# An order of its own for the start of the scan stage of a fused vision, state-space and feed-forward kernel

## The edit

The first unit's setup and its 16 steps get lists of their own, ONE, TWO and START. Each entry is a chain part and the unit it belongs to. ONE holds INNER of unit 0 mixed with NORMS of unit 1; TWO holds the rest of both; START places CONV and INNER of unit 1, NORMS of unit 2, NORMS of unit 3 and CONV of unit 2 in the steps of unit 0. CONV of unit 1 and NORMS of unit 2 are no longer in the setup. Two waits of TensorE follow the new order. ScalarE's common table is loaded by hand once in TWO and once in START.

```diff
--- before.py
+++ after.py
@@ -1078,6 +1078,31 @@
         OFFSET["k_res"] = OFFSET["k_yn"] = 2
         assert TAPS == 4 and NS == len(BETWEEN)
         assert sorted(NORMS + CONV + INNER + POST + ("tables",)) == sorted(c for cs in BETWEEN for c in cs)
+        ONE = (("load", 1), ("n_sq", 1), ("su3", 0), ("dt", 0), ("cvd", 0), ("dbc", 0), ("dbc_cp", 0), ("spill", 0),
+               ("n_var", 1), ("sd_exp", 0), ("n_rs", 1), ("n_norm", 1), ("sd_err", 0), ("sd_ln", 0), ("sd_cor", 0),
+               ("xz2", 0), ("txt", 1), ("n_txt", 1), ("n_bias", 1), ("sd3", 0), ("k_center", 1), ("k_sq", 1), ("du", 0))
+        TWO = (("k_var", 1), ("k_rs", 1), ("k_norm", 1), ("k_rs2", 1), ("k_yn", 1), ("z_tanh", 0), ("tables", 0),
+               ("z_half", 0), ("z_gate", 0), ("k_res", 1))
+        START = ((("load", 2), ("n_sq", 2), ("xz0", 1), ("cv0", 1)),
+                 (("xz1", 1), ("cv1", 1)),
+                 (("n_var", 2), ("su_exp", 1), ("n_rs", 2), ("su_ln", 1), ("su_err", 1)),
+                 (("n_norm", 2), ("su_cor", 1), ("txt", 2), ("n_txt", 2), ("n_bias", 2)),
+                 (("su3", 1), ("k_center", 2), ("k_sq", 2)),
+                 (("k_var", 2), ("k_rs", 2), ("k_norm", 2), ("k_rs2", 2)),
+                 (("k_yn", 2), ("k_res", 2), ("load", 3), ("n_sq", 3)),
+                 (("dt", 1), ("cvd", 1)),
+                 (("dbc", 1), ("dbc_cp", 1), ("spill", 1), ("n_var", 3), ("n_rs", 3)),
+                 (("xz2", 1), ("sd_exp", 1)),
+                 (("n_norm", 3), ("sd_err", 1), ("sd_ln", 1), ("z_tanh", 1), ("tables", 0)),
+                 (("sd_cor", 1), ("txt", 3), ("n_txt", 3), ("n_bias", 3), ("z_half", 1), ("z_gate", 1), ("sd3", 1)),
+                 (("du", 1), ("xz0", 2), ("cv0", 2)),
+                 (("k_center", 3), ("xz1", 2), ("cv1", 2)),
+                 (("k_sq", 3), ("k_var", 3), ("su_exp", 2)),
+                 (("su_ln", 2), ("k_rs", 3), ("su_err", 2), ("su_cor", 2), ("k_rs2", 3), ("k_norm", 3)))
+        assert sorted(ONE + TWO) == sorted([(c, 1) for c in NORMS] + [(c, 0) for c in INNER] + [("tables", 0)])
+        assert sorted(c for cs in START for c in cs) == sorted(
+            [(c, 1) for c in CONV] + [(c, 2) for c in NORMS] + [(c, 1) for c in INNER] + [("tables", 0)] +
+            [(c, 3) for c in NORMS if OFFSET[c] == 3] + [(c, 2) for c in CONV])
         AHEAD, SPREAD_B, SPREAD_C = 2, 5, 3
         LAP = 7 if (PAIRS - 2) % 7 == 0 else 1
         SOFT = {"su": 0, "sd": 1}
@@ -1086,7 +1111,7 @@
 
             return not isinstance(u[0], int) or 2 * u[0] + u[1] + d < UNITS
 
-        def ticks3(norms, conv, inner, post):
+        def ticks3(norms, conv, inner, post, between=None):
 
             on = {3: norms, 2: conv, 1: inner, -1: post}
             for n in range(NS):
@@ -1098,6 +1123,10 @@
                         yield name, 1, n + far - NS
                 if n > 0 or post:
                     yield ("sum", 0, n - 1) if n > 0 else ("sum", -1, NS - 1)
+                if between:
+                    for c, d in between[n]:
+                        yield c, d, 0
+                    continue
                 for c in BETWEEN[n]:
                     if c == "tables":
                         if inner or post:
@@ -1109,16 +1138,15 @@
 
             first, last = (0, 0, 0), (PAIRS - 1, 1, PAIRS - 1)
             run(first, ((c, 0, 0) for c in NORMS + CONV))
-            run(first, ((c, 1, 0) for c in NORMS))
-            run(first, ((c, 0, 0) for c in INNER))
-            run(first, ((c, 1, 0) for c in CONV))
-            run(first, ((c, 2, 0) for c in NORMS if OFFSET[c] == 3))
+            run(first, ((c, d, 0) for c, d in ONE))
             run(first, (("spread_b", 0, n) for n in range(RING)))
             run(first, (("spread_c", 0, n) for n in range(SPREAD_C)))
             run(first, (("ahead", 0, n) for n in range(AHEAD)))
             run(first, (("spread_b", 0, n) for n in range(RING, SPREAD_B)))
+            run(first, ((c, d, 0) for c, d in TWO[:3]))
             run(first, (("decay", 0, 0),))
-            run(first, ticks3(norms=True, conv=True, inner=True, post=False))
+            run(first, ((c, d, 0) for c, d in TWO[3:]))
+            run(first, ticks3(norms=True, conv=True, inner=True, post=False, between=START))
             with eng.Fori(0, (PAIRS - 2) // LAP) as it:
                 at_block()
                 for j in range(LAP):
@@ -1308,8 +1336,10 @@
                 def chain(name, u):
                     par = u[1]
                     if name == "n_var":
-                        if isinstance(u[0], int) and 2 * u[0] + u[1] < 3:
+                        if isinstance(u[0], int) and 2 * u[0] + u[1] in (0, 2):
                             done(pe, "xz_out", shift(u, -1), 1)
+                        elif isinstance(u[0], int) and 2 * u[0] + u[1] == 1:
+                            done(pe, "dt_out", shift(u, -1), 1)
                         else:
                             done(pe, "dt_out", shift(u, -2), 1)
                         done(pe, "n_squared", u)
@@ -1345,7 +1375,7 @@
                     elif name == "dt":
                         done(pe, "su_out", u)
                         done(pe, "f_rstd", shift(u, -2))
-                        if real(u, 1):
+                        if real(u, 1) and not (isinstance(u[0], int) and 2 * u[0] + u[1] == 0):
                             done(pe, "g_normed", shift(u, 1))
                         for k in range(2):
                             pe.matmul(ps[:, 5 + 2 * k, 0:S2], wdt_f, uu[:, par, k, :], start=True, stop=True).then_inc(sems["dt_mm"], 1)
```

## What the kernel has to compute

```python
h = jnp.concatenate([tokens(x), txt], axis=1)              # 64 x 229 x 128
h = h + mamba(_layernorm(h, axis=-1), ...)
h = h + ffn(_layernorm(h, axis=-1), W1, b1, W2, b2)        # tril(W) over features, exact gelu between

def mamba(x, ...):
    xn = layernorm(x) * ln_g + ln_b
    xin, z = jnp.split(xn @ W_proj, 2, axis=-1)
    def direction(u):
        u = softplus(causal_depthwise_conv(u, conv_w) + conv_b)          # 4 taps
        dt, B, C = split(u @ W_x)                                        # 32, 16, 16
        delta = softplus(dt @ W_dt + b_dt)
        h_s = exp(delta * A) * h_(s-1) + delta * B * u                   # scan over 229 tokens, 16 states
        return einsum("sbdn,bsn->bsd", h_s, C) + u * D
    x1, x2 = direction(xin), flip(direction(flip(xin)))
    return x1 * silu(z) + x2 * silu(z) + x
```

## Baseline

| what | value |
|---|---|
| median of 3 runs | 5240.63 us (5232.13 to 5243.64) |
| the profiled execution's own time | 5238.44 us |
| its span | 5236.7 us, 109508 instructions |
| VectorE busy over the span | 4222.8 us (81%) |
| TensorE busy over the span | 4593.2 us (88%) |
| ScalarE, GpSimd busy | 3597.4 us (69%), 1873.5 us (36%) |
| first scan of the first unit starts | 3333.80 us |
| VectorE, 3275 to 3295 us | 2.86 of 20.00 us busy |
| VectorE, 3435 to 3495 us | 56.41 of 60.00 us busy |

### One profiled run, no edit

One profiled execution on the slowest core, in us unless ns is written; L12 is line 12 of the kernel. 1 busy time (PEld: TensorE's weight loads), 2 busy tenths in 40 slices (PEclk: granted clock), 3 DMA queues, 4 the chain that ended last, 5 costly groups with the idle time before them and its releaser, 6 DMA issues. The chain is left out here.

```text
span 5236.7 us, 109508 instructions
## 1 busy us (share of the span) xinstructions
PE 4593.2 (88%) x30645; PEld 2840.0 (54%) x30645; DVE 4222.8 (81%) x10008; ACT 3597.4 (69%) x6866; POOL 1873.5 (36%) x1093
## 2 busy tenths in 40 slices
PE   8899999899999899999999997688888878788886
PEld 8766666566666566666666664233333333333332
DVE  3378878778788677887787884599999999999997
ACT  2267777677777677777677775677767767767664
POOL 3211111011011011110110110677877777777775
PEclk9899999999999899999999998799999999999999
DMA  7243344333444344443334441577778777777776
GB/s 250 63 61 52 51 55 56 53 52 51 55 56 56 48 52 55 56 55 47 53 51 54 56 56 22 171 262 260 263 262 264 260 251 260 267 260 260 258 261 216
DMA packets 387203, 692.21 MB, mean 132 GB/s; under 512 B 49755, under 2 KB 253188, under 8 KB 384260
## 3 DMA queue, kind: packets, MB, share of 16 engines
q1 hardware_dynamic: 386948, 689.39, 52.9%
HBM read 523.03 MB, written 11.26 MB: 102 GB/s over the span
## 5 line engine op out<-in xcount | busy, mean ns | idle before, releaser
L1272 POOL TENSOR_TENSOR arena<-arena 128x916 f32<-128x916 f32 x512 | 1085.0, 2141 | 167.0 <-DVE ps L1601 117.1
L1601 DVE TENSOR_TENSOR_SCAN ps<-ps,arena 128x458 f32<-128x458 f32 x1024 | 1080.9, 1100 | 51.0 <-POOL arena L1272 30.4
L940 DVE TENSOR_REDUCE arena<-ps 128x2 f32<-128x394 f32 (+1 forms) x2048 | 1056.8, 556 | 59.5 <-PE ps L729 52.3
L625 POOL TENSOR_SCALAR arena<-arena 128x788 bf16<-128x788 f32 x128 | 108.8, 850 | 2602.4 <-DVE arena L915 2602.4
L835 ACT ACTIVATE arena<-ps 128x394 f32<-128x394 f32 (+1 forms) x2048 | 901.0, 492 | 118.8 <-PE ps L750 105.9
L1523 ACT ACTIVATE ps<-arena 128x456 f32<-128x456 f32 x1024 | 644.3, 642 | 445.6 <-DVE ps L1601 445.1
L748 PE MATMUL ps<-arena 96*128 96x197 bf16 (+1 forms) x4096 | 805.5, 252 | 51.5 <-DVE arena L955 35.1
L750 PE MATMUL ps<-arena 128*128 128x197 bf16 (+1 forms) x4096 | 801.0, 250 | 0.0
L1399 PE MATMUL ps<-arena,ident 128*128 128x458 f32 x1024 | 529.8, 600 | 218.8 <-DVE arena L1610 216.6
L1610 DVE TENSOR_TENSOR arena<-ps,arena 128x458 f32<-128x458 f32 x1024 | 590.1, 617 | 0.0
L729 PE MATMUL ps<-arena 96*128 96x197 bf16 (+1 forms) x4096 | 538.0, 252 | 7.6 <-DMA arena<-arena 5.7
(11 more groups left out here) (230 smaller groups left out, 7949.6 us busy)
## 6 DMA issues: line engine op xcount, KB each, us to landing
arena<-rows_bc SPq DMA_DIRECT2D x1024, 458.0 KB, 4.9
arena<-arena SPq DMA_DIRECT2D x1536, 98.5 KB, 4.2
arena<-in_x SPq DMA_DIRECT2D x21, 1764.0 KB
out<-arena SPq DMA_DIRECT2D x32, 128.0 KB
rows_bc<-arena SPq DMA_DIRECT2D x64, 57.2 KB
out<-arena SPq DMA_DIRECT2D x32, 101.0 KB
arena<-in_txt SPq DMA_DIRECT2D x32, 32.0 KB, 4.8
arena<-in_L_tok_qkv_w SPq DMA_DIRECT2D x4, 192.0 KB
```

What stands on the lines that cost most here:

```text
L940: dve.tensor_reduce(negmax[0:KT[t], ap, t, 2 * j:2 * j + 2], ps[0:KT[t], j, 0:2 * NT].rearrange("p (b n) -> p b n", b=2), AX.X, ALU.max, n ...
L1272: pool.tensor_tensor(flat(inp[:, n % DEEP]), flat(du[:, par]), bcrep[:, n % RING, 0], ALU.mult).then_inc(sems["m_inp"], 1)
L1601: dve.tensor_tensor_scan(ps[:, 2 + k, 0:S2], ps[:, k, 0:S2], inp[:, n % DEEP, k], 0.0, ALU.mult, ALU.add).then_inc(sems["m_scan"], 1)
```

## On the chip

The edit hardly moved the run time (-0.31%).

The changed kernel takes 5221.8 us (median of 9 runs, 5217.31 to 5226.82) beside 5236.88 us for the kernel before (9 runs, too), run on the same chips. The ratio is 0.9969, with a 95% interval of 0.9959 to 0.9979: faster, by 11 to 21 us.

What follows compares the result with a forecast made beforehand. Nothing was covered before the first scan; afterwards VectorE set the pace. A first scan 30 us earlier, less 2.7 us of VectorE work and 6.5 us of stalls, gave about 21 us gain: 5219 us, 8 times in 10 between 5207 and 5231.

Steps and rivals of the forecast that it cites:

- First scan near 3303 us, 30 us earlier: Setup: with chains moved out and unit 0's inner chain earlier, VectorE's first scan comes near 3303 us, not 3333.8.
- one table load, that of the tanh: Setup: z_gate, now ahead of the first scan, waits for the tanh, its table load and the halving; load not priced separately.
- 2.7 us more work on VectorE: First unit: unit 1's softplus correction and most of unit 2's norm operations add about 2.7 us to the pacing engine.
- 5 to 8 us of stalls: First unit: ScalarE waits in its queue for convolution matmuls, next decay behind; 5 to 8 us allowed, 6.5 in the sum.
- the place foreseen: First steps of unit 0, where xz0 and cv0, then xz1 and cv1, share a step; matmul group 6.02 us on cold TensorE.
- The rival, waits of 2 us in each of 14 steps and no gain: First unit: VectorE, ScalarE and GpSimd wait for each other in whole-chain steps, giving 5241 us; no chance of its own.
- Later units are unchanged: Units after the first: claimed to keep their times, so they add nothing to the sum.
- The sum forecast: Whole kernel: 30 - 2.7 - 6.5, about 21 us gained, for a predicted 5219 us.

## Review

### Why the prediction was right in its time, and where its steps failed

Predicted were 5219 us, 5207 to 5231; measured are 5221.8 us beside 5236.9, a ratio of 0.9969 (0.9959 to 0.9979).

**The main cause.** The kernel is faster since the setup, from the scan stage's first memset to the first scan, fell from 92.1 to 60.1 us, of which 13.0 us came back in the first unit (56.8 to 69.9) and 1.1 in the second. It takes all three parts of the change: the hand-written table load, unit 0's inner chain interleaved with the norms of unit 1, and the convolution chain of unit 1 and the norms of unit 2 moved out of the setup into the first unit's steps. The table load alone brought setup and first unit together from 149.0 to 140.2 us. Added to it, interleaving alone gave 140.3 and moving the chains alone 138.8; only both gave 130.0. Without the table load, interleaving and moving together gave 139.1. These are stretches of one profiled execution each. In device time every one of these kernels was faster than the kernel before, but the intervals of their ratios, 0.9980 to 0.9986, overlap with that of the change, 0.9969.

The reason is that two strands end at the first scan. One is z_gate, the gate of unit 0 on VectorE, behind which the convolution chain of unit 1 and the norms of unit 2 stood: from z_gate to the first scan 35.4 us passed in the kernel before and 27.8 us with the table load alone. Moving these chains takes this strand off the path; interleaving does not make z_gate earlier (58.3 us after the memset, 57.3 without). The other is GpSimd's strand from unit 0's second softplus correction to the first input; interleaving starts it 48.1 us after the memset in place of 60.8, which helps only when the first strand is gone. With the chains moved but not interleaved, VectorE waited 8.97 us for GpSimd at the first scan.

**"First scan near 3303 us, 30 us earlier": right, and for the reasons given.** It came 32.0 us earlier, counted from the stage's first memset, and right behind z_gate, as foreseen. The moved chains and the earlier inner chain are enough for it: with these two and without the table load the setup was 60.8 us.

**The missing term: table loads.** The prediction spoke of one table load, that of the tanh. The kernel before had nine from that tanh on to the first scan, 1.28 us each: the tanh's own, and eight more because Ln and Exp took turns and each turn loaded a table. The load line alone, put into the kernel before, shortened the setup by 7.0 us and the first unit by 1.8. In the changed kernel the moved chains would have taken their loads along into the first unit: with the load line left out there were 13 in it in place of 2, and it lasted 8.4 us longer. The prediction priced the first unit as if there were none and did not say that this hangs on the load line. So that its sum came near is in part luck: without that line the three stretches give 7.8 us in place of 17.9. The Trainium skill, ScalarE: Activation LUTs, section "Table sets: the hidden batching unit", states that one set holds both exp and ln, so that the pair needs one load; with that set loaded by hand the alternating loads are gone from the trace. The same page, section "What ACT_TABLE_LOAD costs", gives about 1.28 us for the load and 1.38 us for a drain with it. The trace agrees on the load and shows no such drain: in the kernel before an activation ends at 3318.37, the load runs from 3318.39 to 3319.67 and the next activation starts at 3319.69, so a turn cost 1.3 us.

**"2.7 us more work on VectorE": nearly right.** Its busy time in the first unit grew by 1.6 us.

**"5 to 8 us of stalls": right for the place foreseen, too small in all.** This is the term of the sum that was mis-sized: VectorE's idle time in the first unit grew by 11.4 us (1.8 to 13.2). The place foreseen holds 7.5 us of waits: ScalarE waits for the convolution's matmuls in the first steps, 3.08 and 4.10 us. By the way foreseen, with the next decay behind the eviction in ScalarE's queue, came 1.85 us of VectorE's waits; the other 5.67 us came since VectorE's own softplus operation of unit 1 stands ahead of the next scan and needs an exponential that ScalarE computes behind the second eviction. With one convolution tap in place of four for unit 1 these 7.5 us became 3.1, and ScalarE still waited 2.32 us for TensorE there. With the evictions one and two steps later, and that softplus operation two steps later with them, they became 0.6, but other waits came up and the first unit fell only from 69.9 to 66.8 us. Not foreseen were 3.7 us in the last three steps, where the chain of unit 2 and the norms of unit 3 meet. For the first of these two waits, 1.95 us, the trace shows the same cause as in the first steps: ScalarE waited 3.33 us for the matmuls of unit 2's convolution, with the next decays behind the eviction. In the second, 1.78 us, VectorE waits for the norm of unit 3, which ScalarE reaches only behind the softplus of unit 2. That another place for unit 2's convolution, whose matmuls stand three steps later than in the usual order, would save these waits is argued only; it was not tried.

**The rival, waits of 2 us in each of 14 steps and no gain: it did not come.** VectorE waited for more than 1 us at five places in the first unit.

**"Later units are unchanged": nearly right.** The second unit took 58.4 us in place of 57.3, but the third 59.8 in place of 60.6, and from the third unit's first scan to the end the two profiles differ by 0.3 us.

The sum forecast was 21 us; the profile shows 32.0 - 13.0 - 1.1 = 17.9 and the medians 15.1. The first scan's 2 us more and the smaller work of VectorE made up for part of the stalls that were missing.

### What to carry to other kernels

When several strands end at the same instruction, parts of a change that each shorten one strand can each measure as next to nothing: here interleaving and moving, each added to the table load, gave 0 and 1.4 us apart and 10 us together, so test pairs before dropping one. Ahead of the pacing engine's first instruction look at every engine's chain, table loads too: one line that loads the common table was worth about half the change. Work moved under a pacing engine is free only if the engines that feed it do not wait in their queues; try an eviction a step or more behind the matmul that it needs, which here took 3.0 us off the first unit.

### What the runs showed of the hardware that was not expected

Table loads placed automatically stood at the changes between Ln and Exp: from the tanh of unit 0 to the end of the first unit there were 12 loads in the old order and 14 in the new one without the load line (in each case one of them written by hand in the first unit's steps). One hand-written load took them to 4, in the old order and in the new one.

In the changed kernel the convolution's eight matmul instructions took 5.93 us at the start of the first unit, at a granted clock of 0.55, and 3.24 us later in it (at 3365.82), at 1.00. TensorE had been idle for 8.06 us before the slow group. Its granted clock was 0.61 in the setup, a mean between its levels of 1.2 and 2.4 GHz, 0.89 in the first unit and 0.97 in the second.
